# Three stages of a transformer kernel in one block, with waits on shared data in place of the meetings between them

## The edit

All stages, and the small piece ahead of them, write into one block, `p.block`. The waits that are added: TensorE's four early projections of the second stage wait for the token tile that they read; VectorE waits for the stores of `kept` before it fills `acc`; in the third stage SyncE and TensorE wait for the last addition of the second.

```diff
+        entry.s_attended = s_added
...
-        block = ctx.enter_context(nc.Block())
+        block = p.block
...
                     if b == 0 and t == 0:
                         pe.wait_ge(s_w, m.done(LOADS1, ("wqk", r, C - 1), d))
+                    if m is start:
+                        pe.wait_ge(ahead.s_x_lo, b * TB + t + 1)
...
+            dve.wait_ge(ahead.s_kept, B * 16)
             for k, x in enumerate(USES1.early):
...
+        ahead.s_x_lo, ahead.s_kept = linear.s_next_lo, linear.s_kept
...
-        block = ctx.enter_context(nc.Block())
+        block = p.block
...
-        block = ctx.enter_context(nc.Block())
+        block = p.block
...
+            sp.wait_ge(entry.s_attended, NG * len(OUTS1.at))
             for o in range(2, HT):
...
                     n = b * HT + o
+                    if n == 0:
+                        pe.wait_ge(entry.s_attended, NG * len(OUTS1.at))
...
-        with nc.Block() as block:
-            @block.gpsimd
-            def _(pool):
...
+        p.block = ctx.enter_context(nc.Block())
+
+        @p.block.gpsimd
+        def _(pool):
+            pool.memset(ident[:], 0.0).then_inc(made, 1)
...
+            pool.wait_ge(made, 3)
```

More of the change, by code:

```diff
@@ L2285, in build @@
                     for layer, tiles in enumerate((2 * TB, TB))]
-        with nc.Block() as block:
-            @block.gpsimd
-            def _(pool):
[L2290 to L2295, removed]
+        p.block = ctx.enter_context(nc.Block())
+        @p.block.gpsimd
+        def _(pool):
+            pool.memset(ident[:], 0.0).then_inc(made, 1)
+            pool.wait_ge(made, 1)
+            pool.affine_select(out=ident[:], in_=ident[:], compare_op=ALU.not_equal, fill=1.0, base=0,
+                               pattern=[[-1, P]], channel_multiplier=1).then_inc(made, 1)
+            pool.memset(half[:], -0.5).then_inc(made, 1)
+            pool.wait_ge(made, 3)
         ahead = Ahead(p, ctx, xT)
```

## The program it belongs to

```python
x = x + _layernorm(_L0_attn_ref(_layernorm(x), Wq, Wk, Wv, Wo))      # causal, rotary, 32 query heads on 8 key heads
x = x + _layernorm(_L0_ffn_ref(_layernorm(x), lora_A, lora_B, W, bias, lora_weights))   # linear with 8 low-rank terms
x = x + _layernorm(_L1_attn_ref(_layernorm(x), Wq, bq, Wk, bk, Wv, bv, Wo, bo, gq, gk)) # 32 heads, q and k RMS-normalised
x = x + _layernorm(_L1_ffn_ref(_layernorm(x), w1, w3, w2, ...))      # silu(h1) * h3, each linear with a low-rank term
```

## The kernel as it stood

| what | before |
|---|---|
| median time of 3 runs (lowest to highest) | 2197.7 us (2197.69 to 2199.21) |
| the profiled execution: its time, and the span of its trace | 2198.5 us, 2196.7 us |
| TensorE busy (share of the span) | 2089.8 us (95%) |
| VectorE busy | 1636.8 us (75%) |
| ScalarE busy | 1348.5 us (61%) |
| GpSimd busy | 1222.3 us (56%) |
| mean granted TensorE clock | 0.984 of full speed |

### Profiler output for the unedited kernel

How to read it: one execution, slowest core, us unless ns; L and a number is a source line. 1 busy time by engine, 2 the same in 40 slices (tenths; PEclk the granted TensorE clock), 3 DMA queues, 4 the chain that set the end, 5 groups by cost and what they waited for, 6 DMA issues and landing times. The chain is left out here.

```text
span 2196.7 us, 37916 instructions
## 1 busy us (share of the span) xinstructions
PE 2089.8 (95%) x10535; PEld 1757.2 (80%) x10535; DVE 1636.8 (75%) x2972; ACT 1348.5 (61%) x3637; POOL 1222.3 (56%) x985
## 2 busy tenths in 40 slices
PE   6999999999999879999999999999999999868998
PEld 4788888888888657888888888888888888756786
DVE  6778888888788776778777777777777787775422
ACT  5777777777776455656566565666656665544321
POOL 3878778787786554546454554545445463354300
PEclk9999999999999989999999999999999999979999
DMA  2644444434444513555454455444554444643210
GB/s 83 131 105 126 108 110 114 115 104 127 102 119 129 140 55 69 105 122 114 114 108 104 109 119 115 109 99 111 118 115 111 99 111 93 142 95 105 87 53 25
DMA packets 219135, 231.69 MB, mean 105 GB/s; under 512 B 100528, under 2 KB 130384, under 8 KB 218992
## 3 DMA queue, kind: packets, MB, share of 16 engines
q1 hardware_dynamic: 218992, 229.97, 43.7%
HBM read 114.23 MB, written 6.55 MB: 55 GB/s over the span
## 5 line engine op out<-in xcount | busy, mean ns | idle before, releaser
L90 POOL TENSOR_TENSOR l_probsT_lo<-l_moved,l_probsT_hi 128x512 fp32r<-128x512 f32 (+2 forms) x256 | 280.4, 1100 | 296.7 <-ACT l_probsT_hi L947 269.2
L941 ACT ACTIVATE l_probs<-l_score,l_negtop 128x512 f32<-128x512 f32 x256 | 175.8, 687 | 373.2 <-DVE l_negtop L1052 359.9
L90 DVE TENSOR_TENSOR l_probsT_lo<-l_moved,l_probsT_hi 128x512 fp32r<-128x512 f32 (+1 forms) x256 | 292.5, 1143 | 37.4 <-ACT l_probsT_hi L947 37.0
L1052 DVE TENSOR_REDUCE l_negtop<-l_score 128x1 f32<-128x512 f32 x256 | 175.7, 687 | 93.1 <-PE l_score L85 90.6
L1833 ACT ACTIVATE l_probs<-l_score,l_negtop 128x128 f32<-128x128 f32 (+3 forms) x256 | 134.7, 526 | 170.3 <-DVE l_negtop L1946 169.4
L83 PE MATMUL l_out<-l_w_out_lo,l_oT_hi 128*128 128x512 f32 x512 | 209.0, 408 | 6.2 <-DVE l_oT_lo L1078 4.0
L83 PE MATMUL l_score<-l_kT_lo,l_qT_hi 128*128 128x512 f32 (+3 forms) x512 | 191.0, 373 | 22.4 <-POOL l_qT_lo L90 8.9
L1946 DVE CUSTOM_DVE_ANT_0 l_score<-l_score,l_mask 128x128 f32<-128x128 f32 (+3 forms) x256 | 125.9, 492 | 106.9 <-PE l_score L85 105.5
L84 PE MATMUL l_out<-l_w_out_hi,l_oT_lo 128*128 128x512 f32 x512 | 201.7, 394 | 0.0
L85 PE MATMUL l_out<-l_w_out_hi,l_oT_hi 128*128 128x512 f32 x512 | 201.5, 393 | 0.0
L83 PE MATMUL l_general<-l_w_qk_lo,xT_hi 128*128 128x512 f32 x504 | 198.1, 393 | 2.5 <-PEq L1452 2.5
(11 more groups left out here) (249 smaller groups left out, 6235.7 us busy)
## 6 DMA issues: line engine op xcount, KB each, us to landing
l_moved<-l_blocks SPq DMA_DIRECT2D x1024, 64.0 KB
l_moved<-l_blocks SPq DMA_DIRECT2D x512, 80.0 KB
l_inv_all<-inv_rows SPq DMA_DIRECT2D x32, 512.0 KB
l_raw_out<-l_wo SPq DMA_DIRECT2D x64, 256.0 KB, 4.3
l_inv_all<-inv_rows SPq DMA_DIRECT2D x64, 256.0 KB
l_raw_q<-l_wq SPq DMA_DIRECT2D x32, 256.0 KB, 4.0
l_raw_qk<-l_wq SPq DMA_DIRECT2D x64, 128.0 KB, 2.8
l_raw_qk<-l_wk SPq DMA_DIRECT2D x64, 128.0 KB, 2.9
```

The source lines that it names most:

```text
L90: return engine.tensor_tensor(out, full, hi.bitcast(F32), ALU.subtract)
L941: act.activation(probs[:, n % NPR], score[n % 2][:], ACT.Exp, bias=negtop[:, n:n + 1], accum_out=total[:, n:n + 1]).then_inc(s_exp, 1)
L1052: dve.tensor_reduce(negtop[:, n:n + 1], score[n % 2][:], AXX, ALU.max, negate=True)\
```

## Timing with the edit

Change in run time: -0.27%.

| what | after |
|---|---|
| median of 8 runs (lowest to highest) | 2191.81 us (2188.04 to 2195.73) |
| the kernel before, measured beside it, 8 runs | 2197.69 us (2194.21 to 2201.52) |
| ratio, 95% interval | 0.9973 (0.9961 to 0.9985): 5.9 us faster, 3.3 to 8.6 |
| the profiled execution: its time, and the span of its trace | 2192.42 us, 2190.6 us |
| TensorE, VectorE, ScalarE, GpSimd busy | 2093.2, 1636.2, 1349.0, 1223.3 us |

A forecast was written before the change was run, and what follows sets the result against it. The prediction took TensorE to bound the kernel in its long middle, with the change acting at three seams: 1.3 + 2.8 + 0.4 = 4.5 us gained, so 2193.2 us, range 2190.6 to 2195.8.

The forecast's parts named there:

- 2.5 to 3.0 us at the first seam: Between first and second stage: TensorE's 2.48 us stand goes, then GpSimd's normalised rows limit it; 2.8 us taken.
- the forecast's cap: First seam: the transposes need GpSimd's normalised rows, ending at 832.61, so the gain is capped at 2.5 to 3.0 us.
- 1.3 us at the start: Program start: without the meeting after the identity, SyncE's first input load goes out near 0.74 instead of 2.02.
- At most 0.4 us at the third stage: Second to third stage: the last add must still end first, so the meeting costs at most 0.4 us.
- A shift at a seam reaches the end whole: Whole kernel: engines feed one another in fixed order through long passes, so a seam's gain was expected whole at the end.
- TensorE is 95% busy in its long middle: Long middle: TensorE bounds the kernel there, 95% busy, but page averages say little about the three seams.
- The sum: Whole kernel: 1.3 us at the start, 2.8 at the first seam and 0.4 at the second, 4.5 us together.
- What was feared: Second stage's opening: repeated slow TensorE stretches and disturbed block moves, ending near 2200 us; slower by over 0.2% given 0.03.

## Afterwards

### Why the prediction was right, and where it was not

The main cause of the gain is that TensorE no longer stands between the first and the second stage. Without the meeting, the stretch from the last transposes of the first stage to the first of the second fell from 12.95 to 9.92 us, 3.03 us less, in the traces; with that meeting alone put back it was 12.99 us again, and the kernel then had no measurable gain left (ratio to before 0.9999, 0.9988 to 1.0010). Holding TensorE alone, with all other engines free to run ahead, gave 12.64 us; holding SyncE alone gave 9.92 us. So it is TensorE's stand that costs, and not the later start of the transfers. That this holds at the seam is shown by the traces. The whole times do not show it by themselves: the ratios lie in the order that this asks for (0.9988 to 0.9990 with the seam open, 0.9993 and 0.9999 with it closed), but their intervals overlap, and by the medians the kernel with nothing but this seam open is level with before.

Point by point:

- *2.5 to 3.0 us at the first seam, because TensorE stands 2.48 us and then meets GpSimd's rows.* Right in mechanism and, to a few hundredths over its upper bound, in size: 3.03 us against 2.8 forecast. The stand was followed by matmuls at the lower clock (granted clock 0.50 from 826 to 829 us before), and they went with it. As forecast, TensorE then caught up with GpSimd, and waited 1.11 us for its normalised rows. Before, the transposes came 2.78 us behind the end of those rows, and this was the forecast's cap; the rows themselves now end 9.77 us behind the start of the last transposes of the first stage instead of 10.17 us, and TensorE starts 0.15 us behind them, which makes 2.78 + 0.40 - 0.15 = 3.03 us.
- *1.3 us at the start, since the first load need not wait for the identity.* Right where it acts: VectorE and TensorE both start 1.31 us earlier. How much of it was handed on stands below.
- *At most 0.4 us at the third stage.* Right but for a few hundredths: 0.43 us, from 0.48 to 0.05 us between the last addition and the first matmul.
- *A shift at a seam reaches the end whole.* This is the step that failed. In long passes it holds: the lead over the trace of before (how much earlier the same TensorE instruction starts) stayed 5.24 us from 893 to 1855 us, though with SyncE held at the first seam 2.0 us were lost inside a pass, between 1654 and 1695 us. For the first seam it holds as far as 886 us, where the lead was 3.4 us as right behind the seam; beyond, the scatter covers it. For the start it does not hold in most traces. Five traces of kernels with no meeting at the start began 1.24 to 1.35 us ahead, and at the matmul that starts at 99.98 us in the trace of before they stood at 1.80, 0.55, 0.00, -0.49 and -0.52 us.

  What the traces show in place of the step is TensorE's clock, which in the stages' beginnings and ends was at its lower level for different lengths in different traces. From TensorE's first instruction to the matmul at 54.37 us the kernel before took 43.50 us at a mean granted clock of 0.92, and the changed kernel 44.76 us at 0.89: its 1.31 us of lead had shrunk to 0.04 us. From 780.88 to 802.43 us of before it was 21.55 us at 0.68 against 22.49 us at 0.58, and the lead fell from 1.28 to 0.34 us. Waits move it too: the growth from 3.4 to 5.2 us behind 886 us (in a repeated run of the same kernel it stayed 3.5 us there) comes for the most part from waits of 0.96 and 0.34 us in the trace of before that the changed kernel did not have. The end of the second stage brought 2.5 us more (7.72 us at its last matmul). Why the clock and these waits fell out as they did was not found.
- *TensorE is 95% busy in its long middle.* The 95% is the mean of the whole span; from 900 to 1890 us it was busy 988.85 of 990 us. The sum does not rest on it.

A lead against one trace also holds what that one trace did. In the opening of the third stage, between 1988 and 2050 us, the changed kernel lost 2.0 us of lead (8.11 to 6.14 us), but the six other traces lost 1.9 to 3.0 us there too, also that of the kernel that had the meeting ahead of the third stage as before. It goes with the clock: one stretch there took 14.05 us at a granted clock of 1.00 in the trace of before, 15.44 us at 0.89 in the changed kernel, and 16.75 us at 0.80 in the kernel with that meeting. So the loss does not come from opening the third seam; whether another trace of before would show it too is not known.

In the profiled execution these gains and losses came out at 6.1 us; in the repeated run's trace at 2.8 us. The three local savings add up to 1.31 + 3.03 + 0.43 = 4.8 us, and the forecast was 4.5 us. Both measurements, 5.9 us (3.3 to 8.6) and 2.6 us (0.4 to 5.1), hold 4.8 us in their intervals, and the measured 2191.8 us lies 1.4 us from the forecast 2193.2 us. That it lies so near is partly luck: the first measurement is above the sum and the repetition below it, and the 1.3 us of the start is a part of the sum that most of the traces do not find again. Nor does time show it: with both the start and the third stage's beginning open and the first seam closed, the ratio was 0.9999 (0.9988 to 1.0010), anything from 2.6 us faster to 2.2 us slower.

What was feared, that TensorE would fall to the lower clock again and again in the second stage's opening and the early loads disturb the block moves, did not come: the granted clock was 1.00 from 820 to 900 us in the changed kernel (0.98 before), and from 820 to 1950 us ScalarE waited 2.5 us for moved blocks (3 times), against 4.7 us (5 times) before.

### What to carry to other kernels

A meeting of all engines costs what the bottleneck engine loses at it, not the time of the meeting. Here that was 3.03 us where TensorE had work ready and 0.43 us where it waited for data anyway, though the meeting itself took only some 0.35 us: most of the stand was the wait for VectorE, the last to come (2.15 of 2.48 us), and matmuls at the lower clock followed it. So look in the trace for the engine that had data at the meeting, see which wait takes over when the meeting goes, and let that wait cap the estimate. A gain of 0.2% has to be read from the same stretch of two traces: whole runs of one kernel here scattered by 5 to 13 us. And it has to be found in more than one pair of traces, since single traces here differed by 2 to 3 us in places that the change did not touch, with TensorE's clock or with a wait that scatters.

### What the runs showed of the hardware

A stand of TensorE of 2.1 to 2.5 us at this place was followed by a stretch at the lower clock in all three kernels that were looked at with a stand (0.87 to 0.88 on average over 13 to 14 us); in the five without one, TensorE waited 1.1 to 1.2 us at the transposes and the clock stayed at 1.00.

A meeting of all engines took 0.35 us, as the mean of 24 in a row at the start, and 0.33 us at the first seam, from the end of VectorE's last operation to TensorE's next matmul.

SyncE's queue of issues scatters. The same 16 issues of the block move, in the second stage's first pass, in before, after, and the kernel with only the first seam open:

```profile
853.76 12.24 SPq L796 DMA_DIRECT2D l_moved<-l_blocks  x16
```

```profile
850.38 10.95 SPq L797 DMA_DIRECT2D l_moved<-l_blocks  x16
```

```profile
853.26 12.49 SPq L797 DMA_DIRECT2D l_moved<-l_blocks  x16
```

Issuing them took 10.95 to 12.49 us in these three, 11.87 us in the repetition of after and 13.92 us with the 24 meetings at the start. In this trace of after it is the fastest, and the lead grew by 1.9 us some 25 us later; in the repetition it did not. That the one came from the other was not tried.
